# Casting the second FFN weight and the output projection's weight in the stages that use them, in a Mamba-2 and FFN layer on eight cores

### What does this kernel compute?

```python
xn = _layernorm(x, axis=-1)
x = x + mamba2(xn, ...) + ffn(xn, W1, W2)
# mamba2: D_MODEL 2048, D_INNER 4096, 64 heads, CHUNK 256
residual = x; xn = rmsnorm(x, norm_w)
proj = xn @ in_proj_w.T                    # 10304 columns
conv_out = silu(rmsnorm(conv4(X, B, C), conv_norm_w))
Y, h = ssd_chunk_scan(X, A, B, C, CHUNK)
Y = rmsnorm(Y, out_norm_w) * silu(gate)
out = residual + Y @ out_proj_w.T
# ffn: D_FF 8192
h = einsum('bsd,fd->bsf', x, W1)
a = gelu(clip(round(h / 0.1)) * 0.1)
y = einsum('bsf,df->bsd', a, W2)
```

### Which lines change?

The scratch tensors and the 32 early casts are gone. The casts of w2 and wo go straight into the slabs in on-chip memory, in the stages that use them, on GpSimd's queue; w2 is then cast once for each half of the tokens. The loads that ScalarE's queue carried (every second tile of x, half of the activations, half of the gated scan output) and its stores of r go to GpSimd's queue. The first slab of the second FFN product starts on the first half of the activations. In the input projection VectorE evacuates all four PSUM banks, where ScalarE copied two of them (the same for the gate slabs). In the scan, the mean square of a chunk is taken in two halves, the first at the sixth of the nine steps.

```diff
--- before.py
+++ after.py
@@ -246,27 +244,7 @@
-    gSc = DGroup(p, "dC")
-    gRc = DGroup(p, "dT2")
-
-    pc_jobs = [("w2", m) for m in range(NK)] + [("wo", m) for m in range(NK)]
-    pc_state = {"i": 0, "w2": [], "wo": []}
-
-    def precast_piece(n=1):
-        for _ in range(n):
-            if pc_state["i"] >= len(pc_jobs):
-                return
-            kind, m = pc_jobs[pc_state["i"]]
-            pc_state["i"] += 1
-            if kind == "w2":
-                src = w2t[:, m * 128:(m + 1) * 128].rearrange(
-                    "(k p) c -> p k c", p=128)
-                dst = w2bf_s[m].rearrange("p (k c) -> p k c", c=128)
...
-            pc_state[kind].append(gG.issue("gpsimd", dst, src))
+    gP = DGroup(p, "dC")
@@ -338,7 +315,6 @@
-            precast_piece(1)
@@ -346,9 +322,9 @@
-                    p.w("scalar", "sE", sc_cnt[k - 2])
-                sv = gSc.issue("scalar", xstage[k % 2][:, :],
-                               xT[k * 128:(k + 1) * 128, :])
+                    p.w("gpsimd", "sE", sc_cnt[k - 2])
+                sv = gP.issue("gpsimd", xstage[k % 2][:, :],
+                              xT[k * 128:(k + 1) * 128, :])
...
@@ -580,27 +554,14 @@
-                p.w("scalar", "tE", tmm[m])
-                p.w("scalar", "vE", p.cnt["vE"])
-
-                def s_ev(e):
-                    e.activation(cslab[:, 3:3 + 512], pb[0][:, :], AF.Copy)
-                    return e.activation(cslab[:, 3 + 512:3 + 1024], pb[1][:, :],
-                                        AF.Copy)
-                sevac[m] = p.o("scalar", s_ev, "sE")
-
                 def v_ev(e, m=m):
                     last = None
-                    for tb in (2, 3):
+                    for tb in range(4):
                         last = e.tensor_tensor(
                             cslab[:, 3 + tb * 512:3 + (tb + 1) * 512],
                             pb[tb][:, :], rmsf_b[:, tb * 512:(tb + 1) * 512], OP.mult)
                     return last
-                p.o("vector", v_ev, "vE")
-                p.w("vector", "sE", sevac[m])
-                vevac.append(p.o("vector", lambda e: e.tensor_tensor(
-                    cslab[:, 3:3 + 1024], cslab[:, 3:3 + 1024],
-                    rmsf_b[:, 0:1024], OP.mult), "vE"))
+                vevac.append(p.o("vector", v_ev, "vE"))
...
@@ -1148,6 +1095,15 @@
+                    if i == 5:
+                        p.w("scalar", "vE", st4["yadd"][3])
+                        p.w("scalar", "tE", st4["states"][3])
+                        sqh0 = p.o("scalar", lambda e: e.activation(
+                            xdec[:, 0:2048], ytok[:, 0:2048], AF.Square), "sE")
+                        p.w("vector", "sE", sqh0)
+                        p.w("vector", "vE")
+                        p.o("vector", lambda e: e.reduce_sum(
+                            yrms[:, 4:5], xdec[:, 0:2048], axis=AX.X), "vE")
...
@@ -1258,43 +1217,43 @@
-        for pr in pc_state["w2"]:
-            p.w("sync", *pr)
-            p.w("scalar", *pr)
...
+                p.w("gpsimd", "tE", p.cnt["tE"])
+            w2sem, t5, v5 = [], [], []
+
+            def w2cast(m):
+                src_ap = w2t[:, m * 128:(m + 1) * 128].rearrange(
+                    "(k p) c -> p k c", p=128)
+                dst_ap = w2slab[m % 2][:, :].rearrange("p (k c) -> p k c", c=128)
+                w2sem.append(gG.issue("gpsimd", dst_ap, src_ap))
+            w2cast(0)
+            w2cast(1)
             asem = [gS.issue("sync", ablock[:, 0:32, :],
...
-                    gSc.issue("scalar", ablock[:, 32:64, :],
-                              a_s[32:64, :, tb2 * 1024:(tb2 + 1) * 1024]
-                              .transpose([1, 0, 2]))]
-            w2sem, t5, v5 = [], [], []
+                    gP.issue("gpsimd", ablock[:, 32:64, :],
+                             a_s[32:64, :, tb2 * 1024:(tb2 + 1) * 1024]
+                             .transpose([1, 0, 2]))]
             for m in range(NK):
-                eng5 = "sync" if m % 2 == 0 else "scalar"
                 if m >= 2:
-                    p.w(eng5, "tE", t5[m - 2])
-                w2sem.append((gS if m % 2 == 0 else gSc).issue(
-                    eng5, w2slab[m % 2][:, :], w2bf_s[m][:, :]))
+                    p.w("gpsimd", "tE", t5[m - 2])
+                    w2cast(m)
...
+                if m == 0:
+                    p.w("tensor", *asem[0])
+                    p.o("tensor", lambda e, f=t_mm: f(e, k0=0, k1=32), "tE")
+                    p.w("tensor", *asem[1])
+                    t5.append(p.o("tensor", lambda e, f=t_mm: f(e, k0=32, k1=64),
+                                  "tE"))
...
@@ -1326,22 +1292,26 @@
+        def wocast(m):
+            src_ap = wot[:, m * 128:(m + 1) * 128].rearrange(
+                "(k p) c -> p k c", p=128)
+            dst_ap = woslab[m % 2][:, :].rearrange("p (k c) -> p k c", c=128)
+            wosem.append(gG.issue("gpsimd", dst_ap, src_ap))
+        wocast(0)
+        wocast(1)
...
-            wosem.append((gS if m % 2 == 0 else gSc).issue(
-                eng6, woslab[m % 2][:, :], wobf_s[m][:, :]))
+                p.w("gpsimd", "vE", f6[m - 2])
+                p.w("gpsimd", "tE", t6[m - 2])
+                wocast(m)
```

More of the change, by code:

```diff
@@ L126, in build @@
     out1_s = nc.dram_tensor("out1_s", [NK, 128, L], F32, kind="Internal").ap()
-    w2bf_s = nc.dram_tensor("w2bf_s", [NK, 128, 64 * 128], BF16, kind="Internal").ap()
-    wobf_s = nc.dram_tensor("wobf_s", [NK, 128, 32 * 128], BF16, kind="Internal").ap()
     dbg = {}
@@ L285, in build @@
         gS.issue("sync", dtw_sb[0:64, :], dtwt)
-        precast_piece(2)
         def g_consts_a(e):
@@ L429, in build @@
         p.w("sync", "sE")
+        p.w("gpsimd", "vE")
+        p.w("gpsimd", "sE")
         for k in range(NK):
-            precast_piece(1)
             if k % 2 == 0:
@@ L438, in build @@
                 if k >= 2:
-                    p.w("scalar", "vE", xcons[k - 2])
-                sv = gSc.issue("scalar", xstage[k % 2][:, :],
-                               xT[k * 128:(k + 1) * 128, :])
+                    p.w("gpsimd", "vE", xcons[k - 2])
+                sv = gP.issue("gpsimd", xstage[k % 2][:, :],
+                              xT[k * 128:(k + 1) * 128, :])
             p.w("vector", *sv)
@@ L478, in build @@
             else:
-                p.w("scalar", "vE")
-                prs.append(gRc.issue("scalar", r_s[k], rstage[k % 2][:, :]))
+                p.w("gpsimd", "vE")
+                prs.append(gP.issue("gpsimd", r_s[k], rstage[k % 2][:, :]))
             rsems.append(prs)
         gR.waitall("sync")
-        gRc.waitall("scalar")
+        gP.waitall("gpsimd")
         gD.waitall("sync")
@@ L517, in build @@
         wsem, vfold, tmm, vevac = [], [], [], []
-        sevac = {}
         statc = {}
@@ L554, in build @@
                 p.w("tensor", "vE", vevac[m - 1])
-                if m - 1 in sevac:
-                    p.w("tensor", "sE", sevac[m - 1])
             def t_mm(e, m=m, w=w):
@@ L668, in v_evg @@
                     return last
[L669 to L673, removed]
+                vevac.append(p.o("vector", v_evg, "vE"))
                 p.w("scalar", "vE")
@@ L1158, in ph4_chunk @@
                 p.w("scalar", "tE", st4["states"][7])
-                ssq = p.o("scalar", lambda e: e.activation(xdec[:, :], ytok[:, :],
-                                                           AF.Square), "sE")
+                ssq = p.o("scalar", lambda e: e.activation(
+                    xdec[:, 2048:4096], ytok[:, 2048:4096], AF.Square), "sE")
                 p.w("vector", "sE", ssq)
-                p.o("vector", lambda e: e.reduce_sum(yrms[:, 0:1], xdec[:, :],
-                                                     axis=AX.X), "vE")
+                p.o("vector", lambda e: e.reduce_sum(
+                    yrms[:, 5:6], xdec[:, 2048:4096], axis=AX.X), "vE")
+                p.w("vector", "vE")
+                p.o("vector", lambda e: e.tensor_tensor(
+                    yrms[:, 0:1], yrms[:, 4:5], yrms[:, 5:6], OP.add), "vE")
                 p.w("vector", "vE")
@@ L1269, in build @@
                 p.w("sync", "tE", p.cnt["tE"])
-                p.w("scalar", "vE", p.cnt["vE"])
-                p.w("scalar", "tE", p.cnt["tE"])
+                p.w("gpsimd", "tE", p.cnt["tE"])
[7 more added lines that the diff above has]
+            w2cast(1)
             asem = [gS.issue("sync", ablock[:, 0:32, :],
@@ L1289, in build, with t_mm @@
                 p.w("tensor", *w2sem[m])
-                for pr in asem:
-                    p.w("tensor", *pr)
                 if m >= 1:
                     p.w("tensor", "vE", v5[m - 1])
-                def t_mm(e, m=m):
+                def t_mm(e, m=m, k0=0, k1=64):
                     last = None
-                    for k in range(64):
+                    for k in range(k0, k1):
                         for tb in range(2):
@@ L1304, in t_mm @@
                     return last
```

(31 more changed lines are left out.)

### What did one profiled run look like?

How to read it: one execution, slowest core, us unless ns; L and a number is a source line. 1 busy time by engine, 2 the same in 40 slices (tenths; PEclk the granted TensorE clock), 3 DMA queues, 4 the chain that set the end, 5 groups by cost and what they waited for, 6 DMA issues and landing times.

```text
span 6737.3 us, 60906 instructions; the slowest of 8 cores (6672.3 to 6737.3 us)
## 1 busy us (share of the span) xinstructions
PE 4391.7 (65%) x22744; PEld 2114.1 (31%) x22744; DVE 2374.3 (35%) x3413; ACT 1155.0 (17%) x1857; POOL 238.2 (4%) x199
## 2 busy tenths in 40 slices
PE   1200088888888576766667676766577667765777
PEld 0000033333333243433334343433233323322333
DVE  0361077776122355545455555545000000000111
ACT  1100011111111233333333333333000000000000
POOL 0001100000000000000000000000000000000000
PEclk8555599999999687777777787777788888887888
DMA  9999934444443223222332323231422332234222
GB/s 107 118 197 92 98 57 63 63 63 63 63 61 57 50 39 66 37 60 41 60 63 44 63 38 65 38 64 36 165 81 84 105 136 92 89 93 119 79 75 81
DMA packets 803122, 516.10 MB, mean 77 GB/s; under 512 B 659472, under 2 KB 741392, under 8 KB 788496
## 3 DMA queue, kind: packets, MB, share of 16 engines
q0 software_dynamic: 496400, 126.10, 21.5%
q1 hardware_dynamic: 258272, 293.81, 13.6%
q10 hardware_dynamic: 48160, 92.28, 4.5%
HBM read 495.64 MB, written 192.94 MB: 102 GB/s over the span
## 4 chain that ended last, share of the span: by engine, by line
PE 61%; issue 14%; DVE 9%; ACT 6%; DMA 5%; another core or an unknown queue 2%; SPq 1%; POOL 1%; DVEq 0%; ACTq 0%; POOLq 0%
PE pb L562 17%; PE pb L785 14%; PE pb L1299 14%; PE pb L1364 7%; DMA arena<-w2bf_s 3%; PE pb L1047 2%; PE pb L1042 2%; DMA arena<-craw_s 1%; SPq L84 1%; PE pb L1045 1%; PE pb L1044 1%; PE pb L1043 1%; DVE arena L1162 1%; ACT arena L996 1%
## 5 line engine op out<-in xcount | busy, mean ns | idle before, releaser
L562 PE MATMUL pb<-arena 128*128 128x512 bf16 (+1 forms) x5184 | 1156.8, 385 | 474.6 <-DVE arena L539 289.8
L1299 PE MATMUL pb<-arena 128*128 128x512 bf16 x4096 | 922.0, 389 | 390.9 <-DMA arena<-w2bf_s 362.9
L785 PE MATMUL pb<-arena 128*128 128x512 bf16 x4096 | 960.2, 398 | 14.0 <-DVE arena L797 14.0
L562 PEld LDWEIGHTS pb<-arena 128*128 128x128 bf16 (+1 forms) x5184 | 508.3, 99 | 1124.7 <-issue 546.7
L1299 PEld LDWEIGHTS pb<-arena 128*128 128x128 bf16 x4096 | 406.3, 100 | 906.3 <-issue 449.4
L1364 PE MATMUL pb<-arena 128*128 128x512 bf16 x2048 | 475.3, 397 | 236.4 <-DVE arena L1350 137.4
L785 PEld LDWEIGHTS pb<-arena 128*128 128x128 bf16 x4096 | 420.2, 103 | 553.8 <-issue 122.7
L1315 DVE TENSOR_TENSOR arena<-pb,arena 128x512 f32<-128x512 f32 x64 | 41.3, 686 | 1269.5 <-PE pb L1299 1269.5
L1364 PEld LDWEIGHTS pb<-arena 128*128 128x128 bf16 x2048 | 206.4, 101 | 505.3 <-issue 285.0
L1042 PE MATMUL pb<-arena,id 64*128 64x128 bf16 x1024 | 265.6, 259 | 69.6 <-ACT arena L1066 69.6
L797 DVE TENSOR_SCALAR arena<-pb 128x512 f32<-128x512 f32 x256 | 177.1, 692 | 379.1 <-ACT arena L810 155.7
(11 more groups left out here) (152 smaller groups left out, 4331.3 us busy)
## 6 DMA issues: line engine op xcount, KB each, us to landing
arena<-w_in POOLq DMA_DIRECT2D x80, 512.0 KB, 6.5
w2bf_s<-w2t POOLq DMA_DIRECT2D x16, 2048.0 KB, 41.0
arena<-w1t POOLq DMA_DIRECT2D x64, 512.0 KB, 8.6
a_s<-arena SPq DMA_DIRECT2D x64, 512.0 KB, 7.0
arena<-w2bf_s ACTq DMA_DIRECT2D x16, 2048.0 KB, 9.9
arena<-w2bf_s SPq DMA_DIRECT2D x16, 2048.0 KB, 13.0
craw_s<-arena SPq DMA_DIRECT2D x48, 512.0 KB, 2.6
arena<-craw_s SPq DMA_DIRECT2D x32, 768.0 KB, 11.7
```

The lines of the kernel that those rows point to most:

```text
L562: last = e.matmul(pb[tb][0:w, :], wf[m % 2][:, k * w:(k + 1) * w], xn[k][:, tb * 512:(tb + 1) * 512], start=(k == 0), stop=(k == NK - 1))
L785: last = e.matmul(pb[idx % 2][:, :], w1b[m % 2][:, k * 128:(k + 1) * 128], xn[k][:, tb * 512:(tb + 1) * 512], start=(k == 0), stop=(k == N ...
L1299: last = e.matmul(pb[2 * (m % 2) + tb][:, :], w2slab[m % 2][:, k * 128:(k + 1) * 128], atile[k][:, tb * 512:(tb + 1) * 512], start=(k == 0 ...
```

### What were the times without the change?

| | |
|---|---|
| time, median of 2 runs | 7195.84 us (7110.03 to 7281.65) |
| profiled execution, its own time | 6738.84 us |
| span of its slowest core | 6737.3 us |
| TensorE matmul busy | 4391.7 us (65%) |
| VectorE busy | 2374.3 us (35%) |
| ScalarE busy | 1155.0 us (17%) |
| software DMA queue (GpSimd's) | 126.10 MB, 21.5% of 16 engines |
| first matmul of the input projection | at 829.03 us |
| second FFN product | from 4705 to 6018 us |
| output projection | from 6018 us to the end |

### What was expected?

The software DMA queue was taken to set the first stage's pace. Savings of 445 + 60 + 50 + 20 = 575 us took the profiled 6738.84 to 6164 and the recorded 7195.84 to 6621; predicted 6520 us, range 6130 to 6700.

### What happened to the run time?

| | before | after |
|---|---|---|
| median of the timed runs | 6922.88 us (6724.55 to 7281.65, 10 runs) | 5998.48 us (5985.33 to 6422.98, 11 runs) |
| profiled execution, its span | 6737.3 us | 5997.9 us |
| start of the chip's work to the first projection matmul | 829.0 us | 358.4 us |
| input projection | 1387.0 us | 1371.2 us |
| first FFN product and scan | 2489.0 us | 2435.5 us |

The stage rows, of the two profiled executions, are cut at the first and the last matmul of the input projection, the last transposes of the scan, and the last evacuation of the second FFN product; their differences (470.6, 15.8, 53.5, 154.2, 45.1) add up to the 739 us between the spans.

The account below looks back on a forecast made before the run.

Parts of the forecast that it names:

- the head of the program: Before the first projection matmul: removing the rewriting of weights as bf16 saves 290 + 95 + 60 = 445 us.
- the wait for the first slab: Start of the input projection: TensorE's 289.8 us wait for the first folded slab of w_in goes, counted as 290 us.
- the excess of the two passes: Passes over x: waits of 195.1 and 221.8 us fall to an estimated 100 and 160, 95 and 60 us less.
- The second FFN product: Stage with w2 cast during the product: 110 us less over 32 slabs, some 50 taken back, leaving 60 less.
- the period of a slab: Second FFN product: 34 us in place of 37.5, from a cast of 26 us, about 31 with residual loads and stores.
- the two starts: Second FFN product: two casts queued before half of the activations at each start take back some 50 us.
- The output projection: Last stage: the 7.13 us wait before every second slab goes, 50 us less.
- The split of the mean square: Scan: splitting the mean square over the scan shortens the chunks' tails, some 20 us less in the sum.
- The evacuation of PSUM by VectorE alone: Input projection: neutral, four short operations replacing a chain over two engines.
- The stated number: Whole kernel: 6520 us predicted, range 6130 to 6700, since recorded times lie far above the profiled one.
- The rival: Second FFN product: eight-core contention stretches the period to 60 us, 720 us more, about 7400; slower by over 2%: 0.04.

### Why was the prediction right in its direction and too small in its size?

**The main cause of the gain is the head of the program.** The 32 casts of w2 and wo stood in GpSimd's queue ahead of the first slab of w_in and filled the DMA engines through the passes over x (DMA share 1.00 from 0 to 829 us, with TensorE busy 71 us of it). In windows (us, busy us and instructions of PE, PEld, DVE, ACT, POOL, granted clock, share of time that the core's 16 DMA engines were busy, GB/s), up to the first projection matmul, before and then after the change:

```profile
0.00:829.00 829.00, 70.79 (x152) 20.41 (x152) 207.09 (x142) 65.56 (x37) 74.68 (x56) 0.58 1.00 123
...
0.00:358.40 358.40, 66.94 (x153) 19.69 (x154) 204.13 (x142) 65.88 (x37) 17.93 (x48) 0.62 0.47 144
```

And the end of GpSimd's queue of casts before the change, with the first slab of w_in behind it (start us, us, engine, line, operation, tiles):

```profile
801.21 1.65 POOL L84 DMA_DIRECT2D wobf_s<-wot  x1 [9.31 <-issue]
802.76 1.25 POOL L84 DMA_DIRECT2D arena<-w_in  x1
```

With the casts alone moved out of that place, and x on its old queues, the first projection matmul came at 348.8 us instead of 829.0; in the changed kernel it came at 358.4. The forecast took 445 us for this part, from the wait for the first slab and the excess of the two passes; 471 was measured. That step held, term by term: the wait of 289.8 us became 7.3, the passes' waits 158.4 (estimated 160) and 74.2 (estimated 100).

**The second FFN product was mis-sized.** The forecast put the period of a slab (start to start) at 34 us in place of 37.5, because a cast of four times the size of a w_in slab would need 26 us and 31 with its neighbours, while TensorE works 30.14 us on a slab; it called the gain there 110 less 50. The casts did land in 24.5 us, but TensorE never waited for one inside a half: the period is 29.53 us, and 15 slabs of the first half take 441 us where they took 554. Behind their first slabs the two halves gain 223 us, not 110, and the two starts cost 69, not 50 (143.2 and 132.1 us until the second slab starts, against 107.4 and 99.2). The windows of the changed kernel (columns as above) show both, start and steady stretch of the first half:

```profile
4165.00:4309.00 144.00, 33.49 (x133) 13.95 (x133) 4.72 (x11) 0.77 (x5) 8.88 (x4) 0.62 0.74 157
4309.00:4749.00 440.00, 415.56 (x1917) 186.40 (x1915) 18.01 (x28) 0.00 (x0) 36.72 (x14) 1.00 0.89 103
```

A DMA share of 0.89 under a TensorE that is busy 94% of the stretch: the casts fit, with 5 us to spare in each period (29.53 less 24.5). The forecast let the cast set the period, added the residual loads and stores to it in full, and put 3 us more on top, for which it gave no reason. In the run TensorE sets the period: 27.80 us of matmuls and 1.7 of evacuation. The 30.14 us that the forecast took for TensorE's work were those of a slab behind a wait.

The forecast did see that the starts would get longer, by two casts queued ahead of half of the activations. The timeline of the first half shows how:

```profile
4176.89 2.74 POOL L84 DMA_DIRECT2D arena<-w2t  x1 [98.88 <-DMA yg_s<-arena]
...
4229.61 2.75 POOL L84 DMA_DIRECT2D arena<-w2t  x1 [49.98 <-issue]
...
4232.35 1.69 POOL L84 DMA_DIRECT2D arena<-a_s  x1
...
4289.99 16.56 PE L1258 MATMUL pb<-arena 128*128 128x512 bf16 x64 [44.41 <-DMA arena<-a_s]
```

GpSimd issued the second cast only 52.7 us after the first, at about the time the first landed, and the load of the second half of the activations stands behind it. In the second half of the tokens it is the same (4750.20, 4803.45 and 4806.18 us). What GpSimd waited for there the profile doesn't show, and no run moved that load ahead of the casts.

**What the forecast did not see is why there was so much to gain there.** The wait of 12.7 us before every second slab was not the price of fetching a slab. With the even slabs asked for on ScalarE's queue, and nothing else changed, the waits went and the stage took 228 us less, reading the same bf16 slabs, at 29.6 us a slab. SyncE's queue held the load of the next even slab behind the store of the odd slab's output. The changed kernel moved the loads to GpSimd's queue, which stores nothing in this stage, and so removed this by the way; it got 154 of those 228 us, since the starts of its halves are longer (143 and 132 us until the second slab, against 104 and 97). Casting straight into the slab made the steady period no shorter than loading bf16 slabs asked for in time.

The Trainium skill ("DMA: Bandwidth & Descriptors", section "Issuing engines are not separate DMA queues") says that transfers started by different engines share the same 16 DMA engines, and that starting them on several saves only the time of issuing. The traces agree as to the sharing: a tile of x on SyncE's and ScalarE's queues took 15.1 and 15.2 us to land while GpSimd's queue was casting, and 6.3 and 5.0 with the casts alone moved away. They add what an issue can wait for: before the change the issue of an even slab's load took 0.43 us, but its place in the queue cost some 31 us of lead (a buffer free at 4810.7 us was asked for at 4842.4), and the load then took 13.0 us to land (median), with TensorE idle.

**The wait cost more than its length, by the clock.** In the kernel before, in windows with the same columns, an even slab behind a wait, the slab after it, the next wait, and the slab behind that:

```profile
4855.50:4885.70 30.20, 30.12 (x128) 12.98 (x128) 0.00 (x0) 0.00 (x0) 0.00 (x0) 0.92 0.00 1
4887.40:4915.20 27.80, 27.77 (x128) 12.38 (x128) 0.00 (x0) 0.00 (x0) 0.00 (x0) 1.00 0.13 38
4916.00:4931.00 15.00, 0.00 (x0) 0.00 (x0) 0.77 (x2) 0.00 (x0) 0.00 (x0) 0.58 0.92 348
4931.20:4961.10 29.90, 29.80 (x128) 12.93 (x128) 0.00 (x0) 0.00 (x0) 0.00 (x0) 0.93 0.00 1
```

In the wait the granted clock falls to 0.58 on average, towards the lower of its two levels (1.2 of 2.4 GHz); the 128 matmuls behind it run at 0.92 or 0.93 and take 30.1 or 29.8 us, those of the next slab 27.8 at 1.00. With the waits gone this too is gone: some 2 us on every second slab, 14 slabs outside the starts, or about 30 us of the 223. The Trainium skill ("TensorE: Matmul & The Clock Gate", section "What's actually happening") describes these two states, throttled when idle and released by activity. These rows agree: 0.58 in the wait, 1.00 in the second slab behind it.

**The smaller terms.** The output projection gained 45 us where 50 were forecast: TensorE's waits for its slabs fell by 57 us (137.4 to 80.1), and its start got 11 longer (98.9 to 109.6). The split of the mean square gained 53 us where 20 were forecast: with the square in one piece the kernel took 52 us more. The forecast had the mechanism, a shorter tail of a chunk on TensorE's path, but gave no working for its size: the wait there fell by 3.5 us in each of 16 chunks (239.5 to 183.4 in all). The evacuation of PSUM by VectorE alone, called neutral, stands in a stage, the input projection, that got 16 us shorter (1371.2 against 1387.0, the latter also with the casts alone moved); it was not run by itself, so that it is the cause is likely but not shown.

**The stated number.** The sum gave 575 us less than 6738.84, that is 6164; 739 were measured between the profiled executions. Of the 164 that it lacks, 94 are the second FFN product, 33 the split, 26 the head and 16 the input projection, less 5 at the output projection. The forecast then said 6520, with 6130 to 6700, to allow for recorded runs that lay far above the profiled execution. The runs of before that the ratio counts take 6724.55 to 6776.81 us, close to the profiled one, and those of after 5985.33 to 5998.81, below the range. The measured ratio on the recorded median of 7195.84 would be 6386. The step that failed was to mix two bases in place of forecasting the difference on one. That 6386 lies within the range is owed to the range reaching over both, and is no support for the sum.

**The rival.** The way in which the time could have grown, casts that contention stretches to a period of 60 us, did not come: a cast landed in 24.5 us with all eight cores casting at once.

### What carries over to other kernels?

Preparing weights in memory ahead of their use is dear where the program has nothing else to do: the 32 casts cost 480 us at the head and 184 spread over the scan. In the stages that use the weights, with w2 cast twice, they cost 73 us in the second FFN product, where the DMA engines had been busy 22% of the time in steady work, and 17 in the output projection, both against slabs of bf16 asked for in time. The 73 are the longer starts of the two halves (143 and 132 us until the second slab, against 104 and 97), where half of the activations stands behind two casts. A prefetch into a second buffer is only a prefetch if its issuing queue reaches it in time: look at what stands ahead of each load on its queue, stores that wait for an evacuation above all. A regular wait on every second tile, with two buffers on two queues, is the sign to look for.

### What did the runs show that was not expected?

- The DMA engines at a share of 0.89 with casts from f32 left a TensorE that reads and loads weights from the same on-chip memory at 27.80 us per 128 matmuls and a granted clock of 1.00, as without the casts.
- A cast of 2 MB lands in 24.5 us, 3.8 times the 6.5 of a quarter of it, and the rate held with the residual loads and the stores of the output beside it (7.4 and 5.3 us for 512 KB each).
- The casts, an estimated 586 us of DMA work (48 MB at the 12.2 us per MB of those that ran alone), found 72% of the DMA engines' time idle in a scan stage of 2489 us, and still cost a third of themselves there when they were moved to it (184 us), of which 133 are the longer wait of a chunk's transposes behind a load that lands later (20.4 us against 11.7).
